# Four tap chunks of image 1 beside the offset conv; ScalarE makes weight diagonals, TensorE sums three x1 chunks

## The diff under test

Image 1's taps: four chunks (`EARLY` = 4) lie beside the offset convolution, and three beside the bands; the early taps are dealt out after every second offset step in place of every one. An image's last chunk has four pairs summed by VectorE, so GpSimd adds four times there in place of six. ScalarE makes the nine diagonals and the high part of the weights, and one of the offset copies of image 0; the three "rows" matmuls get banks of their own. `h_low` of image 1 goes from VectorE to GpSimd. In image 0's x1, TensorE sums chunks 1, 3 and 5 (identity, and two diagonals of the attention weights), ScalarE copies them out; VectorE does both multiply-adds of chunks 0, 2, 4 and 6 itself, and the statistics of all. `keep_clock` goes from 30 to 8 and from 18 to 14 matmuls. The number of bands in which ScalarE makes the cut of `S` follows `EARLY` and falls from 4 to 3.

```diff
 TAP_ORDER = (0, 5, 6, 7, 8, 1, 2, 3, 4)
-PAIR_FIRST, PAIR_SECOND = (1, 3), (2, 4)
-PAIR_ADDED = (3, 5)
-ADDS = TAPS - 1 - len(PAIR_FIRST)
-
-EARLY = 3
...
+PAIRS, LAST_PAIRS = ((1, 2, 3), (3, 4, 5)), ((1, 2, 3), (3, 4, 5), (5, 6, 7), (7, 8, 8))
+ADDS = TAPS - 1 - len(PAIRS)
+IMAGE_ADDS = (CHUNKS - 1) * ADDS + TAPS - 1 - len(LAST_PAIRS)
+IMAGE_PAIRS = (CHUNKS - 1) * len(PAIRS) + len(LAST_PAIRS)
+
+
+def pairs_of(c):
+
+    return LAST_PAIRS if c == CHUNKS - 1 else PAIRS
+
+
+def second_of(c, p):
+    return next((j for j, pair in enumerate(pairs_of(c)) if pair[1] == p), None)
+
+
+def added_at(c):
+
+    pairs = {first: at for first, _, at in pairs_of(c)}
+    return [(p, pairs.get(p, p)) for p in range(1, TAPS) if second_of(c, p) is None]
+
+
+def sums_to(c):
+    return min((c + 1) * ADDS, IMAGE_ADDS)
+
+
+EARLY = 4
 BESIDE_OFF = 3
+ROW_BANKS = ((7, 3, 6), (7, 6, 7))
+BY_PE = (1, 3, 5)
...
-    out += [("w_moments", 0), *k[0:4], ("w_mean", 0), ("w_var", 0), ("w_scale", 0), ("diag", 0, 0), *c1(1, 0), *k[4:6]]
-    out += [("rows", 0, 0), ("diag", 0, 1), ("weights", 0, 0), *k[6:8], ("rows", 0, 1), ("diag", 0, 2), ("weights", 0, 1)]
-    out += [*c1(1, 1), ("rows", 0, 2), ("weights", 0, 2), *em1(1, 0), ("h_low", 1, 0)]
+    out += [("w_moments", 0), *k[0:4], ("w_mean", 0), ("w_var", 0), ("w_scale", 0), *[("diag", 0, p) for p in range(3)]]
+    out += [*c1(1, 0), *k[4:6], *[("rows", 0, p) for p in range(3)], ("weights", 0, 0), ("weights", 0, 1), ("w_low", 0, 0)]
+    out += [("weights", 0, 2), ("w_low", 0, 1), ("w_low", 0, 2), *k[6:8], *c1(1, 1), *em1(1, 0), ("h_low", 1, 0)]
...
-    out += [("logits", 0), ("exp", 0), ("att", 0), ("keep_clock", 30)]
-    out += [("x1_sum", 0, i) for i in range(CHUNKS + 2)]
-    out += [("x1_moments", 0), ("x1_mean", 0), ("keep_clock", 18), ("x1_scale", 0)]
+    out += [("logits", 0), ("exp", 0), ("att", 0), ("keep_clock", 8), ("x1_diag", 0)]
+    out += [("x1_mm", 0, c) for c in BY_PE]
+    for c in range(0, CHUNKS, 2):
+        out += [("x1_dve", 0, c)]
+        out += [("x1_dve", 0, c - 1)] if c else []
+    out += [("x1_moments", 0), ("x1_mean", 0), ("keep_clock", 14), ("x1_scale", 0)]
     out += [("x1_norm", 0, i) for i in range(NORM_PIECES)]
-    out += [("r_clear", 0), ("diag", 1, 0), ("diag", 1, 1), ("diag", 1, 2)]
+    out += [("r_clear", 0), *[("diag", 1, p) for p in range(3)]]
...
         if u < BESIDE_OFF:
-            out += [("rows", 1, u), ("weights", 1, u)]
-        else:
-            beside_off = steps - BESIDE_OFF
-            out += early[(u - BESIDE_OFF) * len(early) // beside_off:(u + 1 - BESIDE_OFF) * len(early) // beside_off]
+            out += [("rows", 1, u), ("weights", 1, u), ("w_low", 1, u)]
+        elif u % 2:
+            beside_off = (steps - BESIDE_OFF + 1) // 2
+            v = (u - BESIDE_OFF) // 2
+            out += early[v * len(early) // beside_off:(v + 1) * len(early) // beside_off]
...
+            def h_low(n, c, sums):
+
+                u = n * CHUNKS + c
+                pool.wait_ge(h_read.sem, u + 1)
+                if sums:
+                    pool.wait_ge(added.sem, sums)
+                rest = chunk(h_of[n], c)[HID:C]
+                pool.tensor_tensor(rest, h_full[:, u % 2, :], rest, ALU.subtract).then_inc(h_ready.sem, 1)
+                pool.wait_ge(h_ready.sem, u + 1)
...
+            def w_diag(n, part):
+
+                if part == 0:
+                    act.wait_ge(gw_ready.sem, n + 1)
+                for t in range(3 * part, 3 * part + 3):
+                    last = nc.scalar.activation(diag[:, t, :], ident[:], ACT.Copy, scale=gw[:, 0, t:t + 1])
+                last.then_inc(diag_ready.sem, 1)
+
+            def weights_high(n, part):
+
+                act.wait_ge(small_read.sem, SMALL["rows", n, part] + 1)
+                nc.scalar.activation(inv_hi[:, 3 * part:3 * part + 3, :], w_full[:, part % 2], ACT.Copy).then_inc(w_first.sem, 1)
...
+            def x1_diag(n):
+
+                act.wait_ge(att_chain.sem, att_chain.value(n + 1, 0))
+                for j in range(2):
+                    nc.scalar.activation(diag[:, j, :], ident[:], ACT.Copy, scale=att[:, j:j + 1]).then_inc(att_diag.sem, 1)
+
+            def x1_keep(n, c):
+                i = BY_PE.index(c)
+                act.wait_ge(x1_mm.sem, i + 1)
+                nc.scalar.activation(chunk(x_of[n], c), bank[BANKS["x1_mm", n, c][0][0]][:, 0:CPX], ACT.Copy).then_inc(x1_kept.sem, 1)
...
+                if n == 0:
+                    act.wait_ge(off_rest.sem, off_rest.value(n, i + 1))
+                    nc.scalar.activation(parts[0:rows, 1, i, :], rests_of[0][0:rows, i, :], ACT.Copy).then_inc(off_mid.sem, 1)
...
-            def w_diag(n, part):
-                for t in range(3 * part, 3 * part + 3):
-                    last = nc.vector.tensor_scalar(diag[:, t, :], ident[:], gw[:, 0, t:t + 1], None, ALU.mult)
-                last.then_inc(diag_ready.sem, 1)
...
-                nc.vector.tensor_copy(inv_hi[:, taps, :], w_full).then_inc(w_first.sem, 1)
+
+            def weights_low(n, part):
+
+                taps = slice(3 * part, 3 * part + 3)
                 dve.wait_ge(w_first.sem, w_first.value(n, part + 1))
-                nc.vector.tensor_tensor(inv_lo[:, taps, :], w_full, inv_hi[:, taps, :], ALU.subtract).then_inc(w_ready.sem, 1)
+                nc.vector.tensor_tensor(inv_lo[:, taps, :], w_full[:, part % 2], inv_hi[:, taps, :], ALU.subtract
+                                        ).then_inc(w_ready.sem, 1)
 
             def tap(n, c, p):
...
-                    j = PAIR_ADDED.index(p)
-                    dve.wait_ge(prod_ready.sem, prod_ready.value(n, c * TAPS + PAIR_SECOND[j] + 1))
-                    first = prod(n, (c * ADDS + j) % PROD_SLOTS)
-                    nc.vector.tensor_tensor(first, first, prod(n, PROD_SLOTS + j), ALU.add).then_inc(pair_ready.sem, 1)
+                for j, (first, second, turn) in enumerate(pairs_of(c)):
+                    if turn == p:
+                        dve.wait_ge(prod_ready.sem, prod_ready.value(n, c * TAPS + second + 1))
+                        sum_to = prod(n, (c * ADDS + add_of(c, first)) % PROD_SLOTS)
+                        nc.vector.tensor_tensor(sum_to, sum_to, prod(n, PROD_SLOTS + j % len(PAIRS)), ALU.add
+                                                ).then_inc(pair_ready.sem, 1)
...
+            def x1_dve(c):
+
+                x = x_of[0]
+                if c in BY_PE:
+                    dve.wait_ge(x1_kept.sem, BY_PE.index(c) + 1)
+                    last = nc.vector.bn_stats(st[:, c, :], chunk(x, c))
+                else:
+                    i = c // 2
+                    nc.vector.scalar_tensor_tensor(chunk(x, c), chunk(y_of[0], c), att[:, 0:1], chunk(x, c), ALU.mult, ALU.add
+                                                   ).then_inc(x1_half.sem, 1)
+                    dve.wait_ge(x1_half.sem, i + 1)
+                    nc.vector.scalar_tensor_tensor(chunk(x, c), chunk(k_of[0], c), att[:, 1:2], chunk(x, c), ALU.mult, ALU.add
+                                                   ).then_inc(x1_ready.sem, 1)
+                    dve.wait_ge(x1_ready.sem, i + 1)
+                    last = nc.vector.bn_stats(st[:, c, :], chunk(x, c))
+                if c == BY_PE[-1]:
+                    chain(x1_chain, 0)(last)
...
+            def x1_sums(n, c):
+
+                bank_free("x1_mm", n, c)
+                place = bank[BANKS["x1_mm", n, c][0][0]][:, 0:CPX]
+                mm(place, ident[:], chunk(x_of[n], c), start=True, stop=False)
+                pe.wait_ge(att_diag.sem, 1)
+                mm(place, diag[:, 0, :], chunk(y_of[n], c), start=False, stop=False)
+                pe.wait_ge(att_diag.sem, 2)
+                mm(place, diag[:, 1, :], chunk(k_of[n], c), start=False, stop=True).then_inc(x1_mm.sem, 1)
```

More of the change, by code:

```diff
@@ L360, in bank_uses @@
         if stage in SMALLS:
-            take((stage, *at), 7)
+            take((stage, *at), ROW_BANKS[at[0]][at[1]] if stage == "rows" else 7)
+        elif stage == "x1_mm":
+            take((stage, *at), BY_PE.index(at[1]))
         elif stage == "ke" and at[2] == 0:
@@ L517, in build @@
         diag = y_im[:, 2 * CPX:2 * CPX + TAPS * C].rearrange("p (t c) -> p t c", t=TAPS)
-        w_full = y_im[:, 2 * CPX + TAPS * C:2 * CPX + (TAPS + 3) * C].rearrange("p (t c) -> p t c", t=3)
+        w_full = y_im[:, 2 * CPX + TAPS * C:2 * CPX + (TAPS + 6) * C].rearrange("p (b t c) -> p b t c", b=2, t=3)
         slow_x = sampled[:, s_edge:s_edge + CPX]
@@ L544, in build @@
         x_chain = sem("x_chain", 4)
-        w_chain = sem("w_chain", 7)
+        w_chain = sem("w_chain", 6)
         x1_chain = sem("x1_chain", 4)
-        y_scaled = sem("y_scaled", CHUNKS)
-        x1_part = sem("x1_part", CHUNKS)
+        y_scaled = sem("y_scaled")
+        x1_part = sem("x1_part")
         d_chain = sem("d_chain", 5)
@@ L578, in build @@
         diag_ready = sem("diag_ready", 3)
+        gw_ready = sem("gw_ready")
```

(112 more changed lines are left out.)

2 lines of the change are left out of this document (1 added, 1 removed).

## The computation

```python
# layer 0, on gn(x), per image 128 x 56 x 56
k = relu(bn(conv3x3(x, ke_w, groups=8)))
w = relu(bn(conv1x1(interleave(x, k), em1_w, groups=2)))
w = gn(conv1x1(w, em2_w, groups=2) + em2_bias)         # 16 groups x 9 taps per pixel
v = bn(conv1x1(x, c1_w, groups=2))
y = sum over 9 taps of shifted(v) * repeat(w, 8 channels)
y = relu(bn(y))
gap = mean(y + k);  a = softmax(se2(relu(bn(se1(gap)))))
x1 = x + y * a[0] + k * a[1]
# layer 1, on gn(x1)
offset = conv3x3(gn(x1), offset_w) + offset_b          # 18 channels
samp = bilinear samples of gn(x1) at 9 taps + offset
out = x1 + relu(gn(einsum(samp, deform_w)))
```

## Where the time went without the edit

| what | before |
|---|---|
| median of 3 runs | 563.66 us (563.60 to 563.72) |
| the profiled execution: its time, its span | 563.47 us, 561.7 us |
| spans of the eight cores | 559.7 to 561.7 us |
| busy: PE, DVE, ACT, POOL | 488.6, 363.2, 348.3, 191.6 us |
| chain that ended last: PE, ACT, DVE, POOL | 56%, 16%, 14%, 1% |
| one GpSimd add of a chunk (L832), mean | 1.08 to 1.10 us |
| one VectorE product of a chunk (L1226), mean | 0.68 us |
| one VectorE pair sum (L1232), mean, from 165 us on | 0.65 us |

### Profiler output for the unedited kernel

The page is one execution under the profiler, slowest core; times in us unless marked ns, Lnnn a source line. Parts: engine busy times, 40 slices in busy tenths (PEclk is TensorE's granted clock), DMA queues, the critical chain, the costliest instruction groups (busy, mean ns, idle before and its releaser), DMA issues.

```text
span 561.7 us, 7920 instructions; the slowest of 8 cores (559.7 to 561.7 us)
## 1 busy us (share of the span) xinstructions
PE 488.6 (87%) x2512; PEld 313.3 (56%) x2512; DVE 363.2 (65%) x815; ACT 348.3 (62%) x805; POOL 191.6 (34%) x404
## 2 busy tenths in 40 slices
PE   0499999999576997889999899999999999999990
PEld 0344334555375343657777665544676767777760
DVE  3402377999877799866766986543756666666404
ACT  1255523343131017998998986756997999999723
POOL 1000004686763276663452633212112444222000
PEclk9999999999877998899999999999999999999996
DMA  8666634040000000000000000000000002000003
GB/s 196 187 148 164 152 78 115 23 115 29 6 1 2 2 13 12 1 2 1 0 1 2 0 2 3 2 15 5 7 1 0 2 1 116 1 1 2 0 1 118
DMA packets 10405, 21.45 MB, mean 38 GB/s; under 512 B 3189, under 2 KB 5257, under 8 KB 10232
## 3 DMA queue, kind: packets, MB, share of 16 engines
q1 hardware_dynamic: 10360, 20.89, 14.3%
HBM read 5.27 MB, written 3.21 MB: 15 GB/s over the span
## 4 chain that ended last, share of the span: by engine, by line
PE 56%; ACT 16%; DVE 14%; issue 7%; SPq 3%; DMA 2%; POOL 1%; ACTq 0%; POOLq 0%; DVEq 0%
PE pair L1592 10%; PE pair L1603 8%; PE pair L1631 6%; PE pair L1576 6%; PE pair L1523 6%; ACT pair L998 5%; PE pair L1559 5%; PE pair L1560 4%; ACT S L1002 3%; ACT sampled L976 3%; PE pair L1614 3%; PE pair L1495 2%; DVE S L1335 2%; DVE x L1275 2%; DVE S L1345 2%
## 5 line engine op out<-in xcount | busy, mean ns | idle before, releaser
L998 ACT ACTIVATE pair<-pair 121x560 f32<-121x560 f32 (+1 forms) x180 | 124.3, 690 | 32.1 <-PE pair L1631 31.9
L1335 DVE SCALAR_TENSOR_TENSOR S<-pair,S 121x280 f32<-121x280 f32 (+1 forms) x180 | 86.7, 481 | 71.9 <-ACT S L1002 70.7
L1592 PE MATMUL pair<-S,gT 121*128 121x225 f32 (+3 forms) x416 | 131.0, 398 | 1.1 <-DVE S L1345 0.5
L1603 PE MATMUL pair<-sampled,def_w 128*128 128x280 f32 (+2 forms) x378 | 123.3, 414 | 0.7 <-ACT sampled L976 0.7
L976 ACT ACTIVATE sampled<-pair 128x225 f32<-128x225 f32 (+2 forms) x208 | 84.2, 406 | 14.5 <-PE pair L1592 13.6
L1226 DVE SCALAR_TENSOR_TENSOR xp<-pair,gw,vp 128x448 f32<-128x448 f32 x119 | 77.7, 677 | 13.2 <-PE pair L1560 11.9
L1002 ACT ACTIVATE S<-pair 121x280 f32<-121x280 f32 (+1 forms) x180 | 79.1, 439 | 0.1
L1603 PEld LDWEIGHTS pair<-sampled,def_w 128*128 128x128 f32 x378 | 69.3, 189 | 13.7 <-issue 1.5
L1592 PEld LDWEIGHTS pair<-S,gT 121*128 121x128 f32 x416 | 67.2, 190 | 13.6 <-ACT sampled L976 3.4
L832 POOL TENSOR_TENSOR y_im<-y_im,xp 128x448 f32<-128x448 f32 x42 | 45.2, 1076 | 50.5 <-DVE xp L1232 45.3
L832 POOL TENSOR_TENSOR xp<-xp 128x448 f32<-128x448 f32 x42 | 46.0, 1096 | 31.3 <-DVE xp L1232 27.3
(11 more groups left out here) (155 smaller groups left out, 675.4 us busy)
## 6 DMA issues: line engine op xcount, KB each, us to landing
stage<-xp SPq DMA_DIRECT2D x48, 130.2 KB, 2.4
stage<-xp SPq DMA_DIRECT2D x72, 72.2 KB, 2.1
x<-in_x SPq DMA_DIRECT2D x2, 896.0 KB, 7.5
out<-d_im SPq DMA_DIRECT2D x1, 1568.0 KB, 5.4
x<-in_x SPq DMA_DIRECT2D x2, 672.0 KB, 9.7
out<-vp SPq DMA_DIRECT2D x3, 448.0 KB, 3.7
def_w<-in_def_w SPq DMA_DIRECT2D x1, 576.0 KB
sel<-in_sel SPq DMA_DIRECT2D x1, 429.6 KB
```

The costliest lines, as they stand in the source:

```text
L998: nc.scalar.activation(both, both, ACT.Abs).then_inc(ax_ready.sem, 1)
L1335: nc.vector.scalar_tensor_tensor(to, bank[2 * (q % 2) + 1][0:SRC, 0:columns(q // TAPS)], -1.0, to, ALU.add, ALU.mult).then_inc(p_ready.sem, 1)
L1592: mm(bank[BANKS["sample", i, k][0][0]][:, 0:nt * SIZE[b] * SIZE[j]], gT[:, j, :], s_of(i)[:, t0:t0 + nt, :, START[j]:START[j] + SIZE[j]], ...
L1603: last = mm(bank[BANKS["conv", i, p][0][0]][:, 0:n], def_w[:, t, :], samples_of(i)[:, t, at:at + n], start=t == 0, stop=t == TAPS - 1)
```

## Expected

VectorE was taken to set the pace between attention and offset convolution, TensorE beside that convolution. Terms -3.5 - 1.5 - 1 - 0.5 + 1.5 = -5 us gave 558.7 us, range 555.0 to 562.5.

## Measured

The edit cost 0.78% of the run time.

The change makes the kernel slower: 568.18 us median of 4 executions against 563.69 us, ratio 1.0078 with a 95% interval of 1.006 to 1.0095.

What follows compares the result with a forecast made beforehand.

Steps and rivals of the forecast that it cites:

- the fourth chunk: Nine more taps beside the offset convolution cost 5.1 us, the bands give back 3.4 and some more; net cost 1.5 us.
- x1 sums: Between attention and offset convolution, TensorE's nine products end about with VectorE's work of about 9.3 us, saving 3.5 us.
- The feared case: Between attention and offset convolution, TensorE at low clock takes twice 0.76 us per product; the stage saves nothing.
- Keep-clock matmuls: Right before the offset convolution, they end after the normalised image is there; four fewer save 1.5 us.
- The tail and the weights of image 0: Image 0's last chunk loses two GpSimd adds, saving 1 us; earlier diagonals and rows save 0.5 us.
- earlier diagonals: In image 0's weights, diagonals and rows come earlier, together saving 0.5 us.
- The rival that the forecast named: Low-clock TensorE saves nothing on x1; offset taps cost 0.8 us each, 7.2 against 3.4 given back: 566 us; slower 0.10.

## Looking back

### Why the prediction was wrong

The forecast was 558.7 us, faster; the kernel took 568.18 us, slower. The main cause of the measured outcome is `h_low` of image 1 (a subtraction on 64x448 values per chunk, whose result TensorE's em2 matmuls read), which the change moves from VectorE to GpSimd, and it had no term in the forecast's sum at all. Added alone to the kernel before, it raised the time from 563.44 to 569.49 us; taken out of the changed kernel, it lowered the time from 568.18 to 562.14 us (ratio to the kernel before from 1.0078 to 0.9977). The second cause, the fourth chunk of taps beside the offset convolution, had a term in the sum, but a net of 1.5 us where it measured 4.05.

Why so small an instruction does that: it takes 1.12 us on GpSimd against 0.62 us on VectorE, but its length is not the price. Its input was ready at 142.0 us, GpSimd first worked off four adds of about 1.2 us that stand ahead in its order, and the result came at 147.2. TensorE takes its matmuls in the order of the list, so the one that needs it held up all of image 0's last taps for 3.62 us, and VectorE idled for 4.46 us. Putting this one instruction (the last chunk's) back on VectorE, and leaving the other six on GpSimd, gave 564.02 us. The other six cost 1.9 us more; why was not isolated, but VectorE's pair sums ran longer beside them (see the last section). The Trainium skill, "GPSIMD Engine Reference", section 4.1, gives elementwise work with two inputs on a tile to VectorE and calls GpSimd about 2x slower at it; the trace agrees, 1.12 against 0.62 us, 1.8 times.

After the wait TensorE ran its taps at the lower level of its clock: 0.58 us a matmul, granted clock 0.74 from 140 to 150 us, where the kernel before had 1.00. It had done nothing for 3.62 us before. The Trainium skill, "TensorE: Matmul & The Clock Gate", Part 1, says that activity releases the throttle and idleness brings it back; the rows agree, since the taps were back at 0.37 us from 151.5 us on.

Step by step:

- **x1 sums, forecast -3.5 us, measured -1.96.** TensorE and VectorE share the sums, as forecast, but VectorE was taken for busy throughout, and it waited 1.41 us for TensorE's first chunk, nearly the whole miss. That chunk was late because the keep-clock matmuls kept TensorE until 167.64 us (the diagonals were there at 166.40) and its first x1 pair lasted 1.40 us at the low clock, where the later ones lasted 0.92. (Eight multiply-adds of 0.66 us and seven statistics of 0.54 are 9.06 us, not the 9.3 of the forecast; from 13.5 less 9.3 to the 3.5 that were counted, 0.7 us are left unsaid.) The feared case, all nine products at the low clock, did not come: from the second product on a pair started every 0.75 us.
- **Keep-clock matmuls, forecast -1.5 us, measured -1.91.** The mechanism held. There were 28 pieces instead of 36, and each took 0.18 us.
- **The tail and the weights of image 0, forecast -1.5 us, measured +6.15.** This is the step that failed. Two fewer GpSimd adds at the tail were counted, and `h_low` on GpSimd was put at nothing without a reason: not what stands ahead of it in GpSimd's order, nor TensorE's wait for it. The "earlier diagonals" were worse, not better: with `h_low` on VectorE, putting image 0's diagonals and high parts back on VectorE in the old order gave a ratio of 0.994 where 0.9977 was had without, 2.1 us. ScalarE's copies for the next matmuls had been queued behind them. With both put back, the attention weights came at 157.5 us against 158.8 in the kernel before (medians of eight cores): the tail's own gain, forecast at 1 us, was there, 1.3.
- **The fourth chunk, forecast +5.1 us in the offset stage and -3.4 in the bands, net +1.5 with some slack; measured +3.85 and -2.1 between the two traces, net +1.75.** The net was close by errors that cancel. With `EARLY` alone set back to 3 the stage took 34.9 us instead of 40.95, and the bands 310.0 instead of 308.0: the chunk costs 6.05 and gives back 2.0, a net of 4.05. The forecast priced a tap at 0.56 us of TensorE and held that VectorE's work still fits; it cost 6.05 / 9 = 0.67, because VectorE does not fit: its pair sums wait for GpSimd's adds, 2.8 us together in this stage against 0.1 with three chunks, its idle time among the products falls from 4.0 to 1.5 us, and in the stretch from 205 to 213 us a tap took 0.86 us of VectorE and GpSimd. Why the bands gave back 2.0 and not 3.4 stays open. What hid both errors are 2.2 us that the other parts of the change gain in this stage (37.1 to 34.9 with three chunks), which had no term: 0.8 ahead of the first tap product, 1.0 among the products, 0.4 behind the last.
- **The rival that the forecast named,** 566 us through the low clock in x1 and 0.8 us a tap, came out slower for the most part by another path. Its own terms give 563.7 - 1.5 - 1 - 0.5 + 7.2 - 3.4 = 564.5 us, not 566. Its dearer tap was half right (0.67 us over the stage), but x1 still gained 1.96 us, and the missing 6 us lay in a part that it did not name.

With `h_low` on VectorE and three chunks, and everything else of the change kept, the kernel took 558.47 us, 1.1% under the kernel before (ratio 0.9892). So the x1 sums, the keep-clock matmuls and the shorter tail gain, as forecast; `h_low` on GpSimd and the fourth chunk lost more than they gained, and the new weights of image 0 lost 2.1 us besides.

### What to carry to other kernels

When an instruction moves to an idle-looking engine, its price is the queue in front of it, not its length: find what its input's time is, what stands ahead of it in the new engine's order, and which engine waits for the result with other work behind that wait. GpSimd was busy for 33% of the span, but for 8.08 of the 10 us from 130 to 140 us, right ahead of this place, and it handed the result over 5 us after its input was ready. When more work goes beside a stage bound by one engine, add up every engine's work per unit there, since nine more taps moved the limit from TensorE to VectorE and GpSimd, with an instruction of one that waits for those of the other. A net that agrees with the forecast shows nothing about its terms; only undoing one part at a time did.

### What the runs showed that was not expected

- VectorE's pair sum, which reads two tensors from SBUF, took 1003 ns at the median beside four chunks and 614 ns beside three, while the tap product, which reads PSUM and one SBUF tensor, kept its 0.67 us in both. The eight cores' traces show when it is long. In the changed kernel with `h_low` back on VectorE, 56 pair sums started while a GpSimd add was running, and every one ended 0.48 to 0.49 us after the end of that add, having taken 0.80 to 1.34 us; the other 200 took 0.60 to 0.63 us. In the kernel before it was 16 of 224, with the same 0.48 to 0.49 us. So the pair sum waits for the add that runs. The Trainium skill, "GPSIMD Engine Reference", section 8, names contention between GpSimd and VectorE instructions with two SBUF inputs, and the traces agree.
- Back-to-back offset steps: in the changed kernel twelve offset matmuls in a row took 1.70 us, and six took 0.95 us in the kernel before, 0.2 us less for two steps. With three chunks of taps in both, the stretch of the tap products took 25.4 us where one step and one or two taps in turn took 26.4. No run changed the dealing alone.
